# Loop bodies of 56, 40 and 16 steps in place of 8 in a two-layer graph network

## The diff under test

The number of steps in a loop body rises from 8 to 56 in the dense embedding, to 40 in the dense convolution, and to 16 in the three edge stages. `UN = 8` stays as the number of input buffers of the embedding. The ranges `LO` to `HI` stay, so the loops now have 2 passes in the embedding (SyncE 1, and the last 56 of its range straight), 3 in the convolution and 2 in each edge stage. In every call of `run_steps` of these functions `UN` becomes `TURN`. No step's work, order or semaphore count is altered.

```diff
 def dense_embed(nc, c, t):
     UN = 8
+    TURN = 56
     LO, HI = 16, 128
...
-            run_steps(sp, step, STEPS, LO, HI - UN, UN)
+            run_steps(sp, step, STEPS, LO, HI - TURN, TURN)
...
-            run_steps(pool, step, STEPS, LO, HI, UN)
+            run_steps(pool, step, STEPS, LO, HI, TURN)
...
-            run_steps(dve, step, STEPS - 1, LO, HI, UN)
+            run_steps(dve, step, STEPS - 1, LO, HI, TURN)
...
 def edge_attention(nc, c, t, layer):
-    UN, LO, HI = 8, 13, 45
+    TURN, LO, HI = 16, 13, 45
...
 def dense_gcn(nc, c, t):
-    UN, LO, HI = 8, 8, 128
+    TURN, LO, HI = 40, 8, 128
...
 def edge_gcn(nc, c, t):
-    UN, LO, HI = 8, 12, 44
+    TURN, LO, HI = 16, 12, 44
...
```

More of the change, by code:

```diff
@@ L1045, in step @@
                     o.then_inc(ss_ready, 1)
-            run_steps(act, step, STEPS, LO, HI, UN)
+            run_steps(act, step, STEPS, LO, HI, TURN)
         @block.tensor
@@ L1096, in step @@
                     o.then_inc(x2_mm, 1)
-            run_steps(pe, step, STEPS + 1, LO, HI, UN)
+            run_steps(pe, step, STEPS + 1, LO, HI, TURN)
 def unpack_lists(nc, c, t):
@@ L1335, in _ @@
             sp.wait_ge(cm_cleared, 1)
-            run_steps(sp, step, EG + SC - 3, LO, HI, UN)
+            run_steps(sp, step, EG + SC - 3, LO, HI, TURN)
         @block.gpsimd
@@ L1531, in _ @@
             dve.wait_ge(cleared, 2 if last else 1)
-            run_steps(dve, step, END, LO, HI, UN)
+            run_steps(dve, step, END, LO, HI, TURN)
             if last:
@@ L1612, in _ @@
             act.preload_act_table_set("natural_log_exp_and_others")
-            run_steps(act, step, EG + (H if last else E), LO, HI, UN)
+            run_steps(act, step, EG + (H if last else E), LO, HI, TURN)
         @block.tensor
@@ L1690, in step @@
                     o.then_inc(kv_mm, 1)
-            run_steps(pe, step, EG + (T if last else C), LO, HI, UN)
+            run_steps(pe, step, EG + (T if last else C), LO, HI, TURN)
 def dense_gcn(nc, c, t):
-    UN, LO, HI = 8, 8, 128
+    TURN, LO, HI = 40, 8, 128
     B, V, M, Z, Q, O = 0, 1, 2, 3, 4, 5
@@ L1760, in _ @@
                 load(g, g)
-            run_steps(sp, step, NG + 1 + O, LO, HI, UN)
+            run_steps(sp, step, NG + 1 + O, LO, HI, TURN)
             for k in range(4):
@@ L1802, in step @@
                     o.then_inc(o_ready, 1)
-            run_steps(dve, step, NG + 1 + O, LO, HI, UN)
+            run_steps(dve, step, NG + 1 + O, LO, HI, TURN)
         @block.scalar
@@ L1836, in step @@
                     nc.scalar.activation(nrm[0:p, q2, 0:n], ss[0:p, q2, 0:n], ACT.Sqrt).then_inc(nrm_ready, 1)
-            run_steps(act, step, NG + 1 + Q, LO, HI, UN)
+            run_steps(act, step, NG + 1 + Q, LO, HI, TURN)
         @block.tensor
@@ L1870, in step @@
                     o.then_inc(h_turned, 1)
-            run_steps(pe, step, NG + 1 + M, LO, HI, UN)
+            run_steps(pe, step, NG + 1 + M, LO, HI, TURN)
 def edge_gcn(nc, c, t):
-    UN, LO, HI = 8, 12, 44
+    TURN, LO, HI = 16, 12, 44
     B, A, C, V, M, Q, O, SC = 1, 2, 3, 4, 5, 6, 7, 8
@@ L2071, in _ @@
             dve.memset(cm[QUAD:, :, :, :], 0.0).then_inc(cm_cleared, 1)
-            run_steps(dve, step, EG + O, LO, HI, UN)
+            run_steps(dve, step, EG + O, LO, HI, TURN)
         @block.scalar
@@ L2121, in step @@
                     nc.scalar.activation(nrm[:, p2, :], ss[:, p2, :], ACT.Sqrt).then_inc(nrm_ready, 1)
-            run_steps(act, step, EG + Q, LO, HI, UN)
+            run_steps(act, step, EG + Q, LO, HI, TURN)
         @block.tensor
@@ L2164, in step @@
                         o.then_inc(turned, 1)
-            run_steps(pe, step, EG + M, LO, HI, UN)
+            run_steps(pe, step, EG + M, LO, HI, TURN)
 _INS = ['x', 'src', 'dst', 'L0_gnn_W_P_w', 'L0_gnn_W_P_b', 'L0_gnn_W_pos', 'L0_gnn_q1', 'L0_gnn_k1', 'L0_gnn_v1',
```

## The program it belongs to

```python
h = maximum(_layernorm(x), 0)
x = x + graph_transformer(h, edges)      # z = h @ W_P + b; two attention layers over the edges; @ inv_w + inv_b
h = maximum(_layernorm(x), 0)
x = x + gcn(h, edges)
# gt_layer: q = e[rows] @ qT; k, v = e[cols] @ kT, vT  (8 heads); att = exp(clip(sum(q*k), -10, 10))
#           att /= segment_sum(att, rows); out = layernorm(segment_sum(att * v, rows) + e) * s + b
# gcn:      H = l2rows(h); local = segment_sum(norm * (H @ W_gcn)[src], dst) + b
#           glob = beta / n * (H @ (H.T @ H) @ W_V);  l2rows(relu(local + glob))
```

## Baseline

| what | before |
|---|---|
| time, median of 3 | 4655.63 us (4637.26 to 4656.06) |
| profiled execution | 4637.36 us, span 4635.7 us |
| TensorE busy / VectorE / ScalarE / GpSimd | 80% / 74% / 56% / 56% |
| mean granted TensorE clock | 0.883 |
| instructions | 81798 |
| dense embedding | about 590 to 1680 us |
| edge attention, layers 1 and 2 | about 1740 to 2540 and 2560 to 3300 us |
| dense convolution | about 3340 to 3800 us |
| edge stage of the convolution | about 3860 to 4620 us |

### One profiled run, no edit

One profiled execution on the slowest core, in us unless ns is written; L12 is line 12 of the kernel. 1 busy time (PEld: TensorE's weight loads), 2 busy tenths in 40 slices (PEclk: granted clock), 3 DMA queues, 4 the chain that ended last, 5 costly groups with the idle time before them and its releaser, 6 DMA issues. The chain is left out here.

```text
span 4635.7 us, 81798 instructions
## 1 busy us (share of the span) xinstructions
PE 3710.8 (80%) x17865; PEld 2866.7 (62%) x17865; DVE 3422.5 (74%) x12813; ACT 2583.3 (56%) x7452; POOL 2609.2 (56%) x3390
## 2 busy tenths in 40 slices
PE   7888177877777767777774888888799996999997
PEld 2366166766666656555553666667577774776665
DVE  7999299999999965555553777778589994665655
ACT  0155177777777753232221455556599994655554
POOL 0077455555555547777775777777300005777775
PEclk9999599999999986666665899999899997999999
DMA  1033477777777754444443443334266664333342
GB/s 32 19 99 101 52 242 232 230 232 236 227 231 239 227 157 130 127 129 125 129 127 91 112 114 111 113 111 118 71 205 215 214 214 122 100 109 112 114 116 79
DMA packets 529978, 668.27 MB, mean 144 GB/s; under 512 B 132902, under 2 KB 391760, under 8 KB 529736
## 3 DMA queue, kind: packets, MB, share of 16 engines
q1 hardware_dynamic: 435656, 436.67, 31.3%
q0 software_dynamic: 94080, 229.20, 17.0%
HBM read 330.69 MB, written 356.05 MB: 148 GB/s over the span
## 5 line engine op out<-in xcount | busy, mean ns | idle before, releaser
L1976 POOL DMA_INDIRECT g_src_rows<-x_rows,g_gather_idx x196 | 191.7, 978 | 577.0 <-DMA g_gather_idx<-lists 512.0
L1344 POOL DMA_INDIRECT dst_rows<-embed,gather_idx x392 | 390.2, 995 | 153.4 <-issue 118.9
L1344 POOL DMA_INDIRECT src_rows<-embed,gather_idx x392 | 380.3, 970 | 119.5 <-issue 117.3
L1547 ACT COPY carry<-ps_a 32x136 f32<-32x136 f32 x392 | 103.9, 265 | 591.2 <-PE ps_a L1646 581.7
L1095 PE MATMUL ps_x<-w2c,e1T 128*128 128x256 f32 (+1 forms) x782 | 223.7, 427 | 246.4 <-DVE x L929 245.8
L1058 PE MATMUL ps_hth<-r,rw 128*128 128x256 f32 x1564 | 376.0, 392 | 0.4 <-ACT rw L991 0.4
L1858 PE MATMUL n_ps_z<-n_wsum,n_hT 128*128 128x256 f32 x1564 | 359.8, 380 | 0.0
L1058 PEld LDWEIGHTS ps_hth<-r,rw 128*128 128x128 f32 x1564 | 312.0, 200 | 48.9 <-ACT rw L991 1.2
L1095 PEld LDWEIGHTS ps_x<-w2c,e1T 128*128 128x128 f32 (+1 forms) x782 | 151.1, 207 | 289.9 <-issue 268.1
L1644 PE MATMUL ps_a<-vals,same_src 128*128 128x136 f32 x784 | 220.1, 369 | 125.0 <-ACT carry L1547 123.1
L1858 PEld LDWEIGHTS n_ps_z<-n_wsum,n_hT 128*128 128x128 f32 x1564 | 287.4, 190 | 34.1 <-DVE n_hT L1779 0.2
(11 more groups left out here) (249 smaller groups left out, 11279.0 us busy)
## 6 DMA issues: line engine op xcount, KB each, us to landing
embed<-xt SPq DMA_DIRECT2D x260, 396.0 KB
embed<-e SPq DMA_DIRECT2D x260, 198.0 KB
x_rows<-x SPq DMA_DIRECT2D x130, 396.0 KB, 4.4
n_x_in<-x_rows SPq DMA_DIRECT2D x130, 396.0 KB
xt<-in_x_dram SPq DMA_DIRECT2D x130, 384.0 KB
out_dram<-n_o_sb SPq DMA_DIRECT2D x130, 384.0 KB
keys<-sorted_key_rows SPq DMA_DIRECT2D x98, 256.0 KB, 3.5
krow<-key_rows SPq DMA_DIRECT2D x49, 256.0 KB
```

The source lines that it names most:

```text
L1344: pool.indirect_dma_start(tile[:, slot, j, :], None, source[:, :], bass.IndirectOffsetOnAxis(idx[:, islot, kind, j:j + 1], 0)).then_inc(lo ...
```

## Measured

New time over old: 0.9898, so faster.

| what | after |
|---|---|
| time, median of 8 | 4603.55 us (4590.51 to 4625.81); the kernel before beside it 4655.85 us (4637.26 to 4666.31) |
| ratio to before | 0.9898, 95% interval 0.9877 to 0.9919: 47 us, between 38 and 57 |
| profiled execution | 4590.51 us, span 4588.8 us, mean granted clock 0.889 |
| instructions | 79919 |

A forecast was written before the change was run, and what follows sets the result against it. VectorE was taken to set the dense embedding's rate, its jumps being on the path. Savings of 37.6 + 3.3 + 3 = 44 us from 4655.6 gave 4612, put lower at 4608 us for the profiled 4637.4; range 4588 to 4632 us.

The forecast's parts named there:

- The embedding: 12 jumps of 3.13 us go, 37.6 us: Dense embedding: VectorE sets the rate and its 13 gaps are 13 jumps back; one stays, 37.6 us go, all on the path.
- The convolution: 12 fewer gaps of 0.28 us, 3.3 us: Dense convolution, 15 passes to 3: ScalarE's 13 unexplained gaps, 3.6 us, are jumps; 12 fewer save 3.3 us.
- The edge stages: 3 us together: Three edge stages, 3 jumps to 1 each: GpSimd's row gathers and TensorE stand ahead of VectorE's gaps; 3 us saved together.
- strongest way to the other side: Three later stages: long bodies not kept near the engine, code fetched in all passes, 3 us per 8 steps, near 4670 us.

## Review

### Why the prediction came out right in the sum, and where two of its terms were wrong

The changed kernel is 47 us faster than before (ratio 0.9898, 0.9877 to 0.9919). The main cause is that VectorE, which sets the rate of the dense embedding, jumps back to the top of its loop once in place of 13 times; each jump had stopped it for 3.1 us. The stop goes with a fetch of instructions: in each of the 13 gaps an 8-KB packet of them starts, 1.6 to 2.3 us after the jump, and the gap is longest where the packet is latest. With the longer body on VectorE in that stage alone, the kernel took 4616.8 us, ratio 0.9924 (0.9898 to 0.9951), and the stage went from 1145.5 to 1104.6 us. With the longer body on every engine but VectorE, all 13 gaps stayed (47.4 us) and the kernel was slower, ratio 1.0042 (1.0023 to 1.0061).

**The embedding: 12 jumps of 3.13 us go, 37.6 us.** Right. The stage fell by 38.6 us in the changed kernel. It rested on two readings that held: 13 gaps for 13 jumps, none with a releaser, and an engine that waits for nobody else over the whole stretch, so that each gap is on the path. That straight code runs without such gaps also held: within bodies of 56 steps VectorE lost 0.7 us to small gaps over 950 us. With 16 steps in this stage (6 jumps) there were 6 gaps of 4.25 us and a stage of 1120.9 us. The price of a jump is not constant, 3.1 to 4.3 us, but it does not grow in step with the body.

**The convolution: 12 fewer gaps of 0.28 us, 3.3 us.** This step failed: the stage took 480.5 us before and after. I counted the jumps that go and took the price of those that stay for unchanged. The 14 gaps of 0.28 us (3.9 us) became two stalls of ScalarE of 3.6 us (7.1 us), as 40 steps no longer had the cheap jump. ScalarE's busy time fell from 469.63 to 467.46 us, which takes back 2.2 of these 3.2 us; why it fell was not shown. With 24 steps the four jumps left stayed at 0.28 us and the stage took 474.8 us.

The prediction's strongest way to the other side named this difference, but let it stall every 8 steps of all three later stages, for 4670 us. What happened is one stall for each jump, two in this stage, and none between them.

**The edge stages: 3 us together.** This term was mis-sized. Alone, the 16-step bodies there gave 17 us (ratio 0.9963, 0.9946 to 0.9980); put back to 8 steps in the changed kernel, they left it at 4624.58 us, ratio 0.9952 (0.9936 to 0.9969). Where the 17 us lie was not shown: the one profiled execution of the edges alone took 4637.32 us, as long as the profiled one before (4637.36). The first layer (798 to 804 us in eight traces) and the last edge stage (770 to 773 us) show no clear part of it; the second layer may hold it, but the groups overlap: 826, 837, 826 and 833 us in four traces with 16 steps, 829, 841, 851 and 855 us in four with 8.

Two stalled jumps fewer there, of 2.5 to 3 us each, are 5 to 6 us. I had called TensorE and the gathers ahead there and so took VectorE's gaps as hidden. But the length of this stage follows the time that TensorE's granted clock is at 1.2 in place of 2.4 GHz: 130 us of 828.7 in the kernel before, 189 us of 855.2 in the longest. And the clock falls near the jumps: in the kernel before TensorE jumps at 2814, 2945 and 3070 us, and it is at 1.2 GHz for 7 to 10 us from 2825, 2951 and 3081 us. Such a fall follows each of the twelve jumps of the four traces with 8 steps and three of the four jumps with 16. That the stalls bring it is likely from this, not shown; and it is a part only, as the longest of these stages has seven more falls away from the jumps and from its ends, the kernel before two. What brings those is open.

**The parts do not simply add.** The embedding's 38.6 us and the edges' 17 us make 56, at the edge of the interval of what was measured. The change without the edges gained 22 us in all, though its embedding was 41.3 us shorter: its second layer was the longest of all (855.2 us, clock 0.89). In the two kernels where the engines other than VectorE had long bodies in the embedding and the second layer kept 8 steps, that layer's three ScalarE jumps cost 2.6 us each in place of 0.27, with its own code the same. These stalls are 7 us at most of the 22 to 27 us by which the layer was longer in the two traces; the rest goes with the clock. The 16-step bodies of the edge stages avoid two of those three jumps. That the sum (44 us predicted, 47 measured) came so near is in part luck: two misses, 3.3 us too many and some 14 too few, and this loss between them.

What puts the price on a jump whose loop has not changed is narrowed down, not settled. ScalarE's body in the second layer was kept with VectorE alone lengthened in the embedding (0.27 us a jump) and fetched in every pass once ScalarE's own embedding code was longer. VectorE's body in the first layer was fetched in every pass in the kernel before, two of its three jumps showing 2.5 us, and with all engines but VectorE lengthened; with VectorE's own embedding code at 56 steps no instruction packet came after its first jump. In each case the price changed with the length of the engine's own earlier code; for VectorE, in the kernel where its embedding body alone was longer, nothing else had changed.

### What to carry to other kernels

Read the price of a loop's jump from the trace before lengthening a loop: an engine that sets the rate, waits for nobody and shows one gap with no releaser per pass gives the whole gap back, while an engine with 0.28 us gaps has almost nothing to give and can lose it when its body gets too long to be kept. Length belongs to the engine that needs it: VectorE alone at 56 steps gave the embedding as much as all five engines together (1104.6 against 1106.9 us), and in the convolution 24 steps beat both 8 and 40 (474.8 against 480.5 us, in one trace). The three together (VectorE alone long in the embedding, 24 in the convolution, 16 at the edges) were not tried.

### What the runs showed of the hardware

- A jump had two prices. Cheap, 0.28 us: ScalarE in the convolution with bodies of 8 and 24 steps (125 and 367 instructions in the trace, with waits and register work). Dear, 2 to 4.3 us: VectorE in the embedding with 8 steps already (440 instructions, 328 of them busy), and VectorE and ScalarE in the convolution with 40 (442 and 609).
- The instruction packets tell the two apart. A body that is dear was fetched in every pass: five packets of 8 KB in each pass of the embedding in the kernel before, one of them in each gap. A body that is cheap was kept: no packet in 14 passes of the convolution with 8 steps. By the totals of the page, lengthening VectorE's body in the embedding left the traffic at 2.11 MB (2.39 before), lengthening the others' raised it to 3.52 MB.
- The Trainium skill, in Advanced Engine Details and Errata, section ISA Cache, gives an engine other than TensorE two cache lines of 256 instructions each. The trace agrees at the ends, with 367 instructions kept and 609 fetched in every pass; but length alone does not decide, as 440 instructions, which are fewer than 512, were fetched in every pass too.
- The same loop can have either price. ScalarE's 8-step loop of the second layer (331 instructions) had jumps of 0.27 us in one program and 2.6 us in another; VectorE's of the first layer (279 instructions) was fetched in every pass in two programs and in none after its first jump in two others. Each time the engine's own earlier code differed. Worked out from the lines that the Trainium skill gives in Advanced Engine Details and Errata, section ISA Cache, a body that fits two of them by its length could still touch three, depending on where it begins; no run here moved a loop on purpose, so this reason stays a guess.
- VectorE's jump was dearer in the kernels where the other engines' code was long as well: 3.1 us (all short), 3.65 us (the others at 56), 4.25 us (all at 16, its own body too).
